# Node rows of a graph network: one masked copy in place of two, and another order in two of its loops

## What was changed

The unmasked copy of the node rows is gone; the masked rows are stored to `x2_dram`, in rows of 512 B, since they lie 132 elements apart. The masked rows get a second buffer, in the space of the unmasked ones, and the squares of `p1_second` write to another scratch tile. In the loops of layers 0 and 1 the calls of TensorE, ScalarE and VectorE are put in another order; layer 1 on ScalarE runs its second copy one group late. The lookup loop and the loop of layer 2 change only by the removed copy and the second buffer.

```diff
@@ -190,7 +190,10 @@
         pZ = ctx.enter_context(nc.psum_tensor("pZ", [P, 1024], f32))
         pW = acc[:, :, :].rearrange("p a c -> p (a c)")
 
-        EQF, M, WAT, AT2 = 6, 7, 8, 9
+        EQF, M, WAT, JUNK = 6, 7, 8, 9
+
+        def masked(u):
+            return (XM[:, :, :], WK[:, 4:6, :].rearrange("p a c -> p (a c)")[:, 0:G * CW].rearrange("p (k c) -> p k c", k=G))[u]
 
         def elu_exp(u):
             return scratch((10, 11)[u])
@@ -266,8 +269,8 @@
         zgroup = sem("zero_group_stored")
         tab_stored = sem("lookup_stored")
         rk_l, eq_built = [sem("rowkeys0"), sem("rowkeys1")], step("eq_built", 1)
-        p1 = {k: step("p1_" + k, 1 if k in ("mm", "xm") else 0) for k in
-              ("mm", "sq", "sqrt", "r", "s", "sq2", "sqrt2", "r2", "rm", "x2", "xm", "gram")}
+        p1 = {k: step("p1_" + k, 1 if k in ("mm", "xm", "gram") else 0) for k in
+              ("mm", "sq", "sqrt", "r", "s", "sq2", "sqrt2", "r2", "rm", "xm", "gram")}
         p1_x, p1_st = [sem("nodes_x0"), sem("nodes_x1")], [sem("p1_stored0"), sem("p1_stored1")]
 
         ag = {k: step("agg_" + k) for k in ("eqf", "m", "mmT", "aT", "mmP", "p", "cnt")}
@@ -378,8 +381,8 @@
                 sp.dma_start(WK[:, u, :], xT[bass.ds(q, 1), :, :].rearrange("a p c -> p (a c)")).then_inc(p1_x[u], 16)
 
             def p1_store(q, u):
-                wait(sp, p1["x2"], p1["x2"].done(q))
-                sp.dma_start(x2_dram[bass.ds(q, 1), :, :].rearrange("a p c -> p (a c)"), WK[:, 4 + u, :]).then_inc(p1_st[u], 16)
+                wait(sp, p1["xm"], p1["xm"].done(q))
+                sp.dma_start(x2_dram[bass.ds(q, 1), :, :].rearrange("a p (k f) -> p (a k) f", k=G), masked(u)[:, :, 0:D]).then_inc(p1_st[u], 16)
 
             def table_view(n, q, width):
                 return table[n].rearrange("(t p) w -> p t w", p=P)[:, span(q), 0:width]
@@ -697,7 +700,7 @@
                     mm(to[:, a * D:b * D].rearrange("p (k f) -> p k f", f=D), ones3[0:3, :],
                        row_parts[0:3, :].unsqueeze(1).broadcast_to([3, b - a, D]), start=True, stop=False, skip_group_check=True)
 
-            for st in (ohmm, p1["mm"], xs["T"], d2["zd"], s4["zs"], p2["r7"], p2["T"]):
+            for st in (ohmm, p1["mm"], p1["gram"], xs["T"], d2["zd"], s4["zs"], p2["r7"], p2["T"]):
                 pe.sem_inc(st.sem, 1)
 
             pe.wait_ge(s_wts, 16 * 19)
@@ -756,10 +759,10 @@
                     last = mm(tiles(to)[:, k, :], WK[:, u, k * P:(k + 1) * P], wM[:, :], start=False, stop=True, skip_group_check=True)
                 last.then_inc(p1["mm"].sem, 1)
 
-            def p1_gram(q):
+            def p1_gram(q, u):
                 wait(pe, p1["xm"], p1["xm"].done(q))
                 for k in range(G):
-                    last = mm(acc[:, 0, 0:D + 1], XM[:, k, 0:D], XM[:, k, 0:D + 1], start=False, stop=False, skip_group_check=True)
+                    last = mm(acc[:, 0, 0:D + 1], masked(u)[:, k, 0:D], masked(u)[:, k, 0:D + 1], start=False, stop=False, skip_group_check=True)
                 last.then_inc(p1["gram"].sem, 1)
 
             def agg_sums(n, q):
@@ -810,7 +813,7 @@
             def loop_b(q, i, u, more):
                 if more:
                     p1_mm(q + 2, i + 1, u, (pX, pY)[u], by_turns=True)
-                p1_gram(q)
+                p1_gram(q, u)
 
 
             p1_mm(0, 0, 0)
@@ -819,15 +822,21 @@
             each_group(pe, loop_b)
             def agg_and_p1(n, w):
 
+                def next_rows(q, i, u):
+                    p1_mm(q + ((n + 1) * EG + 2), i + ((n + 1) * (EG // 2) + 1), u)
+
                 def body(q, i, u, more):
+                    if n == 1:
+                        p1_gram(q + (n + 1) * EG, u)
                     agg_sums(n, q)
-                    if more:
-                        p1_mm(q + ((n + 1) * EG + 2), i + ((n + 1) * (EG // 2) + 1), u)
+                    if n == 1 and more:
+                        next_rows(q, i, u)
                     agg_product(n, q, w)
-                    if more:
-                        p1_gram(q + ((n + 1) * EG + 1))
+                    if n == 0:
+                        p1_gram(q + (n + 1) * EG, u)
+                        if more:
+                            next_rows(q, i, u)
                 p1_mm((n + 1) * EG + 1, (n + 1) * (EG // 2), 1)
-                p1_gram((n + 1) * EG)
                 each_group(pe, body)
 
 
@@ -858,11 +867,11 @@
                 hold(pe)
                 columns(pZ, ((w1a, flat(YS[:, span(q), :])), (w1b, WK[:, 10 + u, :]))).then_inc(s2["z1"].sem, 1)
                 if more:
-                    p1_gram(q + (3 * EG + 1))
+                    p1_gram(q + (3 * EG + 1), 1 - u)
 
 
             p1_mm(3 * EG + 1, 3 * (EG // 2), 1)
-            p1_gram(3 * EG)
+            p1_gram(3 * EG, 0)
             each_group(pe, loop_e)
             wait(pe, p1["s"], p1["s"].prev(NG + 1))
 
@@ -1053,11 +1062,10 @@
                 A(SD1, SS1, ACT.Sqrt, bias=eps_ln[:, 0:1], scale=1.0 / D).then_inc(p1["sqrt"].sem, 1)
 
             def p1_second(q, h, u):
-                wait(act, p1_st[u], h * 16)
                 wait(act, p1["sqrt2"], p1["sqrt2"].prev(q))
                 wait(act, p1["s"], p1["s"].done(q))
                 hold(act)
-                square_sums(scratch(2 + u), scratch(4 + u), SS2, p1["sq2"])
+                square_sums(scratch(2 + u), scratch(JUNK), SS2, p1["sq2"])
                 wait(act, p1["sq2"], p1["sq2"].done(q))
                 wait(act, p1["r2"], p1["r2"].prev(q))
                 hold(act)
@@ -1115,16 +1123,16 @@
             A(NS[:, :], RR, ACT.Sqrt).then_inc(ns_sq.sem, 1)
             ns_ready.passed(act)
             def loop_c(q, i, u, more):
-                if more:
-                    p1_second(q + (EG + 1), i + (EG // 2 + u), 1 - u)
                 agg_sums(0, q)
                 if more:
 
                     wait(act, ag["cnt"], ag["cnt"].done(q))
                     agg_eq(0, q + 1)
                 if more:
+                    p1_second(q + (EG + 1), i + (EG // 2 + u), 1 - u)
+                agg_rows(0, q, i, u)
+                if more:
                     p1_first(q + (EG + 2), u)
-                agg_rows(0, q, i, u)
 
 
             agg_eq(0, 0)
@@ -1151,25 +1159,24 @@
                 hold(act)
                 A(SD3, SS3, ACT.Sqrt, bias=eps_ln[:, 0:1], scale=1.0 / D).then_inc(s1["sqrt"].sem, 1)
 
-            def loop_d(q, i, u, more):
-                if more:
+            def loop_d(q, i, u, first, more):
+                s1_norm(q)
+                p1_first(q + (2 * EG + 1), 1 - u)
+                if not first:
+                    agg_rows(1, q - 1, i - 1 + u, 1 - u)
+                if more:
+                    s1_degree(q + 1)
                     p1_second(q + (2 * EG + 1), i + (EG + u), 1 - u)
-                    s1_degree(q + 1)
                 agg_sums(1, q)
                 if more:
-                    p1_first(q + (2 * EG + 2), u)
-                agg_rows(1, q, i, u)
-                if more:
                     agg_eq(1, q + 1)
-                    s1_norm(q + 1)
 
 
             p1_second(2 * EG, EG, 0)
             s1_degree(0)
-            p1_first(2 * EG + 1, 1)
             agg_eq(1, 0)
-            s1_norm(0)
-            each_group(act, loop_d)
+            each_lagged(act, loop_d)
+            agg_rows(1, EG - 1, EG // 2 - 1, 1)
             def s2_first(q):
                 wait(act, s2["r"], s2["r"].prev(q))
                 wait(act, s2["ag"], s2["ag"].done(q))
@@ -1587,16 +1594,13 @@
                 invert(p1["r2"], q, R2, SD2, p1["sqrt2"])
                 wait(dve, p1["r2"], p1["r2"].done(q))
                 tt(RM, R2, MASK[:, span(q)], ALU.mult).then_inc(p1["rm"].sem, 1)
-                for k in range(G):
-                    last = ts(scratch(4 + u)[:, k, :], scratch(2 + u)[:, k, :], R2[:, k:k + 1], None, ALU.mult)
-                last.then_inc(p1["x2"].sem, 1)
-
-                wait(dve, p1["gram"], p1["gram"].prev(q))
+                wait(dve, p1_st[u], h * 16)
+                wait(dve, p1["gram"], p1["gram"].prev2(q))
                 wait(dve, p1["rm"], p1["rm"].done(q))
                 hold(dve)
-                dve.tensor_copy(XM[:, :, D], MASK[:, span(q)])
-                for k in range(G):
-                    last = ts(XM[:, k, 0:D], scratch(2 + u)[:, k, :], RM[:, k:k + 1], None, ALU.mult)
+                dve.tensor_copy(masked(u)[:, :, D], MASK[:, span(q)])
+                for k in range(G):
+                    last = ts(masked(u)[:, k, 0:D], scratch(2 + u)[:, k, :], RM[:, k:k + 1], None, ALU.mult)
                 last.then_inc(p1["xm"].sem, 1)
 
             def p1_this(n, q, i, u):
@@ -1637,7 +1641,6 @@
             with dve.Fori(0, EG // 2) as i:
                 for u in (0, 1):
                     q = i * 2 + u
-                    p1_this(1, q, i, u)
                     wait(dve, ag["mmT"], ag["mmT"].prev(q))
                     for k in range(G):
```

(65 more changed lines are left out.)

## The program it belongs to

```python
x = _layernorm(x + _L0_gnn_ref(x, src, dst, ...))   # (segment_sum(h[src] -> dst) * norm, x) @ W_aggr
x = _layernorm(x + _L1_gnn_ref(x, src, dst, ...))   # relu(segment_sum(...) * norm @ W + b)
x = _layernorm(x + _L2_gnn_ref(x, edge_index, edge_attr, ...))  # two batch norms over edges, nodes
x = _layernorm(x + _L3_gnn_ref(x, edge_index, edge_weight, ...))

h = elu(batchnorm_train(h @ W1 + b1, g1, be1))      # in layer 2, over the edges
z = jnp.concatenate([x, agg], axis=1)
return elu(batchnorm_train(z @ W2 + b2, g2, be2))   # its moments need x^T x over all nodes
```

## Baseline

| | |
|---|---|
| time, median of 3 runs | 1961.98 us (1959.83 to 1964.37) |
| the profiled execution | 1962.88 us, span 1961.1 us |
| TensorE, matmuls busy | 1317.2 us (67%) |
| VectorE busy | 1236.7 us (63%) |
| ScalarE busy | 1071.4 us (55%) |
| GpSimd busy | 843.0 us (43%) |
| mean granted TensorE clock | 0.827 of full speed |

### Its profile

One profiled execution on the slowest core, in us unless ns is written; L12 is line 12 of the kernel. 1 busy time (PEld: TensorE's weight loads), 2 busy tenths in 40 slices (PEclk: granted clock), 3 DMA queues, 4 the chain that ended last, 5 costly groups with the idle time before them and its releaser, 6 DMA issues. The chain is left out here.

```text
span 1961.1 us, 33612 instructions
## 1 busy us (share of the span) xinstructions
PE 1317.2 (67%) x7732; PEld 1053.5 (54%) x7732; DVE 1236.7 (63%) x4754; ACT 1071.4 (55%) x4475; POOL 843.0 (43%) x856
## 2 busy tenths in 40 slices
PE   3775566766466564677566645676999899998430
PEld 1443455665465553455465544455878687786420
DVE  6664776765566645988588862224647677776760
ACT  1333444665466642554567742225867677777970
POOL 4773673000644405455475515551113233332776
PEclk9986777999677876878888877888999999998565
DMA  3112443444566645656356549983249655554321
GB/s 85 47 47 74 141 141 104 125 131 127 86 113 116 132 102 82 137 123 118 102 164 172 167 140 150 142 152 67 76 143 310 202 152 150 154 156 139 92 80 38
DMA packets 222266, 244.20 MB, mean 125 GB/s; under 512 B 21129, under 2 KB 177942, under 8 KB 222218
## 3 DMA queue, kind: packets, MB, share of 16 engines
q1 hardware_dynamic: 200138, 205.85, 33.7%
q0 software_dynamic: 22080, 37.82, 16.4%
HBM read 145.88 MB, written 98.98 MB: 125 GB/s over the span
## 5 line engine op out<-in xcount | busy, mean ns | idle before, releaser
L592 POOL DMA_INDIRECT GS<-sums,IX x294 | 289.4, 984 | 117.4 <-issue 85.5
L592 POOL DMA_INDIRECT GS<-in_x,IX x196 | 201.5, 1028 | 75.9 <-issue 52.2
L660 POOL TENSOR_TENSOR GS<-WK,pn 128x896 f32<-128x896 f32 x56 | 113.7, 2031 | 237.2 <-ACT pn L1370 237.2
L762 PE MATMUL acc<-XM 128*128 128x129 f32 x784 | 122.0, 317 | 132.6 <-DVE XM L1599 132.6
L762 PEld LDWEIGHTS acc<-XM 128*128 128x128 f32 x784 | 111.0, 225 | 147.2 <-DVE XM L1599 147.2
L1040 ACT ACTIVATE WK<-WK 128x128 f32<-128x128 f32 x490 | 144.1, 295 | 58.1 <-DVE WK L1581 44.3
L1040 ACT ACTIVATE WK<-pX 128x128 f32<-128x128 f32 x350 | 91.2, 292 | 90.5 <-PE pX L756 56.1
L756 PEld LDWEIGHTS pX<-wM,WK 128*128 128x128 f32 x700 | 117.3, 260 | 26.7 <-issue 26.7
L756 PE MATMUL pX<-wM,WK 128*128 128x128 f32 x700 | 129.3, 357 | 0.0
L685 POOL DMA_INDIRECT out<-YS,OUTI x98 | 103.1, 1052 | 50.4 <-issue 28.3
L622 POOL DMA_INDIRECT sums<-LR,REPI x4 | 4.0, 1010 | 267.5 <-issue 173.0
(11 more groups left out here) (362 smaller groups left out, 4053.3 us busy)
## 6 DMA issues: line engine op xcount, KB each, us to landing
WK<-x_dram SPq DMA_DIRECT2D x60, 448.0 KB, 4.0
WK<-in_xT SPq DMA_DIRECT2D x58, 448.0 KB, 5.5
x_dram<-WK SPq DMA_DIRECT2D x56, 448.0 KB, 5.3
out<-GS SPq DMA_DIRECT2D x56, 448.0 KB, 3.2
sums<-PT SPq DMA_DIRECT2D x42, 448.0 KB, 3.0
WK<-sums SPq DMA_DIRECT2D x28, 448.0 KB, 5.3
sums<-PT SPq DMA_DIRECT2D x14, 462.0 KB, 4.2
XM<-sums SPq DMA_DIRECT2D x14, 462.0 KB, 3.8
```

Of the source, the lines that this page charges most:

```text
L592: pool.indirect_dma_start(GS[:, u, k, 0:width], None, rows_of, bass.IndirectOffsetOnAxis(ap=IX[:, u, k:k + 1], axis=0)).then_inc(gathered[ ...
L660: pool.tensor_tensor(GS[:, u, :, 0:D], scratch(10 + u), pn[:, u, 4, :].unsqueeze(2).broadcast_to([P, G, D]), ALU.mult)\
L762: last = mm(acc[:, 0, 0:D + 1], XM[:, k, 0:D], XM[:, k, 0:D + 1], start=False, stop=False, skip_group_check=True)
```

## On the chip

Faster: a run takes 2.5% less time than it did.

The changed kernel took 1910.91 us (median of 4 runs, 1909.41 to 1914.29) against 1960.9 us before: a ratio of 0.9748, with a 95% interval of 0.9724 to 0.9772. The profiled execution took 1910.05 us, and its span is 1908.3 us. VectorE's busy time fell from 1236.7 to 1164.8 us, by 72 us; the span fell by 52.8 us. So the two don't match, and the place of the gain has to be read loop by loop.

What follows compares the result with a forecast made beforehand. Bounds: GpSimd's gathers in the lookup loop, a TensorE ring in layer 0, ScalarE in layer 1, a 12.3 us ring in layer 2. Gains 2 + 14 + 31 + 11 = 58 us, kept as 50, gave 1912 us, range 1885 to 1942.

Steps and rivals of the forecast that it cites:

- four terms: Gains forecast by loop: lookup loop 2 us, layer 0 14, layer 1 31, layer 2 11; 58 in all, 50 kept.
- no gain while GpSimd's gathers fill it: Lookup loop: GpSimd 94.7 us busy, 39.5 idle, so VectorE's saving stays idle; some 2 us gained at its end.
- ScalarE's list would bind: Layer 1: ScalarE's squares and copies, with VectorE's 2.3 us between, bind; 15.4 to 13.2 us a group, 31 us gained.
- the 11.9 forecast for the full clock: Layer 1: squares 2.6, 2.5 and 2.6, VectorE's reciprocal and sum 2.3, two copies 1.9 us a group.
- The 1.3 us a group that were allowed for TensorE's lower clock: Layer 1: matmuls at the lower clock add one to two microseconds, so 13.2 us a group instead of 11.9.
- the messages fill VectorE's wait: Layer 0: the messages fill the 2.82 us a group that VectorE idles waiting for the second root.
- a ring of 9.6 us through TensorE: Layer 0: sums' copy, product, Gram matrix, next rows, squares and root, handoffs bind; 10.6 to 9.6 us a group, 14 gained.
- The strongest way to slower: Layer 0's ring takes 14 us at TensorE's lower clock, 48 us lost, layer 1 gains nothing: 1990 us; slower 0.07.
- VectorE binds: Layer 2: VectorE has hardly an idle moment in its 13.1 us a group; the removed copy is 1.46 us.
- a ring of 12.3 us: Layer 2: the ring through norm, transposes, copy, product and root limits the gain to 0.8 us a group, 11 us.
- its 83.4 us of VectorE: All four loops: VectorE's time over the kernel for the copy to be removed, one of two scaled copies.
- The store in rows of 512 B: The new store writes rows of 512 B, as the sums' stores do already; no cost was put on it.

## Looking back

### Why the total was right and three of its four terms were not

The main cause of the gain is the new order of layer 1's loop. With that loop alone put back in its old order, the copy still removed, the kernel took 1948.78 us, 0.9974 of the time before, against 0.9748 for the whole change: the group of layer 1 went from 12.56 us back to 15.16, and the whole of layer 1 from 200.2 us to 242.0. With the copy removed and both loops in their old order it took 1940.35 us, 0.9915.

A ring, below, is a chain of steps, each waiting for the one before, that closes from one group of a loop to the next and so sets the time of a group.

- **The total.** Forecast was a gain of 50 us, a time of 1912 us; measured were 1910.91 us. But the four terms were 2, 14, 31 and 11 us, 58 in all, of which 50 were kept, and the trace has 10.9 for the first two together, 42.8 and about 3. The errors cancelled, so that the total came out so close is luck.
- **Lookup loop: no gain while GpSimd's gathers fill it.** Right. The group took 9.52 us before and 9.64 after, and GpSimd's busy time there is the same to 0.1 us. The 2 us at the loop's end can't be told apart from layer 0's own change.
- **Layer 1: ScalarE's list would bind, 13.2 us a group with some matmuls at the lower clock, 31 us in all.** The gain came by the way that was named, through ScalarE's waits, but the term was too small, and ScalarE is not what binds in most groups. Its ring closed in the two groups of 11.2 and 11.3 us, near the 11.9 forecast for the full clock. In the others VectorE waited for GpSimd's gathers to land, 26.7 us in 12 waits where it had waited for none before; the forecast put that at nothing. The mean is 12.56. The 1.3 us a group that were allowed for TensorE's lower clock are about what the gathers added, which is luck. The gain is 2.87 us a group, or 37 us over 13 of them, and 5 us more between the last group and layer 2. Two moves carry it: the messages ahead of the node rows' sum (undone alone: 1.26 us a group more, 0.9853 of the time before) and the second copy of the sums one group late (undone alone: 1.76 us more, 0.9874). Both take away a wait of ScalarE for a product that TensorE had only just been given.
- **Layer 0: the messages fill VectorE's wait, and a ring of 9.6 us through TensorE binds, 14 us in all.** The ring was right at full clock, with groups of 9.0 to 9.4 us. The step that failed is that the product on it always takes 1.8 us: in other groups it took up to 3.3 us, the group 10.6 to 11.1, and the mean is 10.03, with a granted clock of 0.89 against 1.00 before. The strongest way to slower that had been named, this ring with TensorE at its lower clock, came about in part. And the old order needed only the copy's removal: with it layer 0 took 9.53 us a group, at a clock of 1.00, since there VectorE and ScalarE wait for each other and neither for TensorE. So the new order of this loop gave back 0.5 us a group, about 6.5 us.
- **Layer 2: VectorE binds, then a ring of 12.3 us, 11 us in all.** This term failed; about 3 us came, no more than the spread, since five other kernels without the copy took 14.49 to 14.63 us a group there, against 14.39 before. Two steps were wrong. The group before was put at 13.1 us, which holds for a few of its groups, while the mean was 14.39. And the ring was reckoned with node rows of 1.83 us, but in the changed kernel they took up to 3.35: 12.3 + 1.5 = 13.8, and the trace has 13.9. With the copy made again, and all else as changed, the rows took 1.83 us and the group 13.5, though TensorE's clock was no higher on the whole, 0.87 against 0.88 over two groups: its lower level fell on the Gram matrix and the transposes instead. What decides where it falls stays open. It is not the copy alone, as in the kernel before, with the copy, the rows took 1.83 us in three groups and 3.3 to 3.4 in the seven behind them. The Trainium skill, "TensorE: Matmul & The Clock Gate", section "What's actually happening", says that the array's clock is gated by how busy it has lately been, and that "the default state is throttled, and activity releases the throttle". The traces agree: with the copy the clock fell behind 3.65 us in which TensorE stood idle, and without it behind waits of 0.76, 1.99 and 1.48 us with 1.83 and 0.98 us of matmuls between them.
- **What the removed copy is worth.** The forecast began from its 83.4 us of VectorE. In the new order they are worth nothing that can be measured: with the copy made again the kernel took 0.9739 (0.9687 to 0.979) of the time before. In layer 1 the freed time became waiting: VectorE waited 6.6 us for the gathers with the copy and 26.7 without. In the old order of both loops the copy cost 1.09 us a group in layer 0, where it was on the ring, and 0.34 in layer 1.
- **The store in rows of 512 B was counted as free.** The trace agrees as far as it goes: from issue to landing it took a median of 4.8 us after and 5.3 before. In layer 1 alone it took longer, 8.9 against 6.8 us. Nothing on the engines is seen waiting for it, but VectorE waits there for the gathers, at a DMA share of 0.87. The new store by itself doesn't bring that: with the copy alone removed, in the old order, the share was 0.62 and VectorE waited for no gather. What the store adds to it in the new order was not tested.

What stays open: whether layer 0 in its old order makes the whole kernel faster than the changed one. It took 0.9714 (0.966 to 0.9769) against 0.9748 (0.9724 to 0.9772), and there only the time of its groups tells the two apart; with layer 1 in its old order too the whole time does, 1940.35 us against 1948.78 with layer 0's new one. In layer 1 the second buffer and TensorE's own calls were not undone alone, so their part in the new order is not known.

### What to carry to other kernels

For each loop, write down the ring that closes from one group to the next, and ask of each removed instruction whether it is on that ring: 83 us of VectorE were worth nothing off it, while another order of the same calls took 2.6 us from every group of layer 1. Ask too which ring binds next: here it ran through the gathers, which no engine had waited for in that loop before. Price TensorE's part of a ring at both levels of its clock: with the same granted clock the lower level fell on the ring in one kernel and beside it in the other. Judge each loop by itself as well as the total: here one reordered loop gave some 42 us, and the other gave some back.

### What the runs showed of the hardware

- The same granted clock can cost a loop different times. In layer 2 it was 0.87 over two groups with the copy made again and 0.88 without, but the same 14 matmul records of node rows took 1.83 us in the one and 3.35 in the other, and the group 13.5 and 13.9 us, as the lower level fell on other matmuls.
- With 12.56 us a group in layer 1 VectorE waited 26.7 us for the gathers, with 15.43 us for none, though GpSimd was busy for 88 us in both. The packets of the gathers' queue took 55.6% of the 16 DMA engines' time there, against 38.8%.
- Granted clocks of 1.00 and 0.89 over layer 0 went with 9.53 and 10.03 us a group, though TensorE was busy for more of the time at 0.89 (104 us of 129 against 93 of 123): its own instructions took longer.
- Issuing the store whose source rows lie apart took SyncE's queue a median of 0.56 us, against 0.36 before, and the packets of the whole run rose from 222,266 to 265,274 for the same 244.20 MB.
